# Where SyncE issues the setup transfers: ahead of or behind the first unit's stack loads, in a two-layer adaLN attention and mixture-of-experts kernel

### Which function is being tuned?

```
x = L0_attn_x                                   # (32, 256, 128)
for layer in (0, 1):
    sa, ca, ga, sb, cb, gb = modulation(silu(c) @ wmod)   # per sequence; |ga|, |gb| kept >= 0.25
    h = layernorm(x) * (1 + ca) + sa
    q, k, v = h @ Wq, h @ Wk, h @ Wv            # 16 heads of 8
    scores = q k^T / sqrt(8)  (+ slopes * (key - query) in layer 0)
    x = x + ga * (softmax(scores) @ v) @ Wo
    h = layernorm(x) * (1 + cb) + sb
    x = x + gb * moe(h)                         # top 2 of 16 experts, (+ shared expert in layer 1)
```

### Which lines change?

SyncE calls its `setup()` at step -10 instead of step -4. Between the two lies step -7, the `stack_rows` of unit 0, so its four loads are now issued behind the setup's waits and transfers; nothing else on any engine changes place.

```diff
                     stack_rows(u)
                     if u.no in (B, B + 1, B + 2):
                         no_bias(u)
-                if step == SETUP + 10:
+                if step == SETUP + 4:
                     setup()
                 for half, store, rows in ((0, 15, 18), (1, 23, 26)):
                     u = at(step, store)
```

### What does the profiler show before the change?

One profiled execution on the slowest core, in us unless ns is written; L12 is line 12 of the kernel. 1 busy time (PEld: TensorE's weight loads), 2 busy tenths in 40 slices (PEclk: granted clock), 3 DMA queues, 4 the chain that ended last, 5 costly groups with the idle time before them and its releaser, 6 DMA issues.

```text
span 1688.1 us, 45414 instructions
## 1 busy us (share of the span) xinstructions
PE 1352.2 (80%) x14409; PEld 836.2 (50%) x14409; DVE 1300.2 (77%) x3854; ACT 1087.5 (64%) x2558; POOL 1011.3 (60%) x1416
## 2 busy tenths in 40 slices
PE   2788888888888878888998889989899868875531
PEld 1244444455555545555555555655555535544531
DVE  5689898778887897889988898989878857744431
ACT  1388787677677767777777667776777656642321
POOL 1223335733584777577866777576756782686563
PEclk9999999899999989999999999999999979987766
DMA  4766675567677777777667667776767756656763
GB/s 103 171 161 162 143 160 134 154 151 173 158 186 170 177 173 181 191 174 170 178 168 184 151 152 181 186 178 161 189 163 194 196 159 153 170 166 174 219 196 96
DMA packets 447672, 283.04 MB, mean 168 GB/s; under 512 B 33772, under 2 KB 436750, under 8 KB 447438
## 3 DMA queue, kind: packets, MB, share of 16 engines
q1 hardware_dynamic: 412334, 237.12, 57.1%
q0 software_dynamic: 16384, 33.59, 7.2%
q10 hardware_dynamic: 18720, 9.44, 1.9%
HBM read 171.75 MB, written 108.18 MB: 166 GB/s over the span
## 4 chain that ended last, share of the span: by engine, by line
POOL 26%; PE 24%; DVE 23%; issue 17%; DMA 5%; ACT 3%; SPq 2%; POOLq 0%; DVEq 0%; ACTq 0%
DVE mx L1657 10%; POOL slot_dram L696 8%; PE ps_job L1109 5%; POOL y_in L717 5%; PE ps_s L1243 3%; PE ps_q L1082 3%; DMA h_blk<-slot_dram 2%; POOL ln_rs L662 2%; POOL qk_part L743 2%; POOL qk_rest L739 2%; DMA k_stk<-part_dram 2%; PE ps_q L1065 1%; POOL x L729 1%; PE ps_q L1097 1%; PE ps_job L1130 1%
## 5 line engine op out<-in xcount | busy, mean ns | idle before, releaser
L1657 DVE TENSOR_REDUCE mx<-ps_s 128x2 f32<-128x512 f32 x1024 | 655.9, 683 | 102.0 <-PE ps_s L1243 100.4
L894 ACT ACTIVATE prob<-ps_st 128x512 f32<-128x512 f32 x1024 | 557.0, 595 | 90.0 <-PE ps_st L1249 87.4
L1243 PE MATMUL ps_s<-k_stk,q_stk 51*128 51x256 bf16 x2048 | 358.9, 281 | 127.1 <-DVE mx L1657 68.2
L1249 PE MATMUL ps_st<-q_stk,k_stk 53*128 53x256 bf16 x2048 | 353.2, 280 | 6.5 <-ACT prob L894 6.2
L1109 PE MATMUL ps_job<-prob,v_ext 128*32 128x256 f32 x4096 | 291.5, 404 | 27.7 <-issue 10.5
L1243 PEld LDWEIGHTS ps_s<-k_stk,q_stk 51*128 51x128 bf16 x2048 | 141.3, 96 | 321.9 <-DVE mx L1657 197.4
L696 POOL DMA_INDIRECT slot_dram<-h_row,slot x256 | 255.7, 999 | 71.0 <-issue 64.8
L717 POOL DMA_INDIRECT y_in<-y_dram,slot x224 | 222.4, 993 | 79.7 <-issue 51.7
L836 ACT ACTIVATE o_sb<-ps_job 128x256 f32<-128x256 f32 x256 | 97.1, 379 | 174.2 <-PE ps_job L1109 170.7
L1109 PEld LDWEIGHTS ps_job<-prob,v_ext 128*32 128x32 f32 x4096 | 116.7, 113 | 132.8 <-issue 36.8
L739 POOL TENSOR_TENSOR qk_rest<-qk_f,qk_part 128x512 f32<-128x512 f32 x64 | 74.6, 1165 | 157.7 <-ACT qk_part L927 157.4
(11 more groups left out here) (206 smaller groups left out, 2640.4 us busy)
## 6 DMA issues: line engine op xcount, KB each, us to landing
w_q<-in_we SPq DMA_DIRECT2D x376, 128.0 KB
h_blk<-slot_dram SPq DMA_DIRECT2D x50, 512.0 KB
part_dram<-qk_part SPq DMA_DIRECT2D x128, 192.0 KB
q_stk<-part_dram SPq DMA_DIRECT2D x128, 192.0 KB
k_stk<-part_dram SPq DMA_DIRECT2D x128, 192.0 KB
y_dram<-y_sb SPq DMA_DIRECT2D x46, 512.0 KB, 3.3
part_dram<-qk_part SPq DMA_DIRECT2D x128, 128.0 KB
mod_in<-row_dram SPq DMA_DIRECT2D x64, 192.0 KB
```

Of the source, the lines that this page charges most:

```text
L894: sc.activation(prob[:, (k ^ 1) % 8, :], ps_st[k % 2][:], ACT.Exp).then_inc(exp_done, 1)
L1243: mm = pe.matmul(ps_s[j % 2][:, t * S:(t + 1) * S], q_stk[us.tri][r0:r0 + R_BIAS, hp, t * P:(t + 1) * P], k_stk[us.tri][r0:r0 + R_BIAS, hp ...
L1249: mm = pe.matmul(ps_st[k % 2][:, t * S:(t + 1) * S], k_stk[ut.tri][r1:r1 + R_MAX, hp, t * P:(t + 1) * P], q_stk[ut.tri][r1:r1 + R_MAX, hp, ...
L1657: dve.tensor_reduce(mx[:, hp // 4, :, 4 * par + hp % 4], ps_s[j % 2][:].rearrange("p (t s) -> p t s", s=S), AX_X, ALU.max).then_inc(max_do ...
```

### What were the times without the change?

| what | value |
|---|---|
| median of 3 executions | 1696.31 us |
| lowest, highest | 1690.38, 1699.63 us |
| the profiled execution, its own time | 1690.38 us |
| its span in the trace | 1688.1 us |
| PE busy | 1352.2 us (80%) |
| DVE busy | 1300.2 us (77%) |
| ACT busy | 1087.5 us (64%) |
| POOL busy | 1011.3 us (60%) |
| mean granted TensorE clock | 0.93 |

### What did the forecast say?

The prediction took PE and DVE steps in fixed order to carry any fill delay to the end: unit 1 starting 10.0 us late gave 1696.3 + 10.0 = 1706.3 us, predicted as 1706, between 1698 and 1714.

### Faster or slower?

Change in run time: +0.6%.

The changed kernel took 1700.38 us (median of 20 executions, 1688.98 to 1716.47), the kernel before 1690.08 us (median of 20, 1680.56 to 1699.63). The ratio is 1.006, with a 95% interval of 1.0038 to 1.0082: slower by 10.1 us on 1690, between 6.4 and 13.9. The spans of the two profiled executions are 1701.2 and 1688.1 us, 13.1 us apart.

The account below looks back on a forecast made before the run.

Parts of the forecast that it names:

- the setup would still end near 55 us: SyncE's setup in the fill: still ends at about 54.99 us, with unit 0's four stack loads moved behind it.
- room in a queue that is lacking: SyncE's setup: its waits are for DVE and for room behind the 3 MB of x, the 5.27 us issue.
- unit 0's scores start 12.9 us late: PE in the fill: unit 0's scores start near 61.5 instead of 48.63 us.
- the landing of the stacks: Unit 0's stack loads: 1.9 us to issue, then landed 4.6 us later, as unit 1's did.
- unit 0's stretch on TensorE is 15.0 us: PE between unit 0's and unit 1's scores: 15.0 us, so unit 1 can start at 76.5 us.
- the 2.93 us wait before unit 1 goes away: PE before unit 1: its stack has landed by 69 us, so the old wait goes; unit 1 starts 10.0 us late.
- a shift of the whole pipeline is not given back: All later work hangs on PE and DVE steps in fixed order, so the 10.0 us stay: 1706.3 us.
- The way in which the kernel might not have become slower: SyncE's x loads get through some 3 us earlier, next units' DMA waits shrink as much: about 4 us left, 1700 us.

### Why was the prediction right?

The main cause: the four loads that bring the queries and keys of the first sequence (unit 0's stacks) from DRAM stood in SyncE's single instruction stream behind a setup that ends at 55 us, above all behind a 3 MB load of x, so TensorE stood for 14.05 us before its first scores. Two things are taken off on the way to the next sequence (unit 1): the 2.93 us that TensorE used to wait before it, and 0.5 us by which unit 0's own stretch was shorter. The 10.7 us that were left went through to the end: 1700.38 us against 1690.08, ratio 1.006 (1.0038 to 1.0082), or 10.1 us.

Step by step:

- That the setup would still end near 55 us, and the stacks be issued then: forecast 54.99, issued at 54.96 us. The bias store of the setup waits for VectorE until 43.0 us in every order of SyncE's stream that was run. The x load then takes 4.73 us to issue and the next small transfer, a 24 KB readback, 5.27 us. The evidence that those 5 us belong to the x load: with only x put behind the stacks, the same small readback took 0.30 us and the next transfer behind x got 5.1 us extra; with VectorE held 13.4 us longer while the pipeline fills, in the first 60 us, the readback came 9.5 us behind the end of x's issue and took 0.31 us. That it is room in a queue that is lacking, as the prediction put it, fits this but was not observed itself. The Trainium skill, page "DMA: Bandwidth & Descriptors", section "Issuing engines are not separate DMA queues", says that the time a sequencer spends to start a DMA is usually small relative to the DMA itself. For the readback behind the x load this trace differs: 5.27 us of issue for a transfer that had landed after 9.4 us. With VectorE held it agrees better: 0.31 us of issue, landed after 1.8 us.
- That unit 0's scores start 12.9 us late, at 61.5 us: measured 62.75, 14.1 us late. The term that was short is the landing of the stacks, taken as 4.6 us behind the last issue from the loads of unit 1; here it was 5.9 us (56.82 to 62.75). Why it was longer stays open. Two things differ from the loads that it was taken from: the transfers ahead of the stacks were still on their way (the readback landed only at 58.2 us, where in the kernel before it had landed at 57.6, ahead of the loads issued from 60.04), and the stores of the next unit's parts were issued right behind them (56.86) and not 2 us later.
- That unit 0's stretch on TensorE is 15.0 us and the 2.93 us wait before unit 1 goes away: measured 14.5 us (62.75 to 77.27), with no wait. Unit 1's stacks were issued 4.7 us later than before (64.76 against 60.04), not about 2, since they wait for the stores of unit 1's parts, which now stand behind unit 0's stacks; that cost nothing, since they were wanted only at 77.27. The two errors in size, 1.2 us too little and 0.5 too much, partly cancel: 10.7 us late where 10.0 was forecast.
- That a shift of the whole pipeline is not given back: this was only argued from the fixed order of steps, and the runs support it. The table has every kernel that was run, its starts and times in us later than the kernel before. The landmark is VectorE's copy of the block owners, at 283 us (first group) and 818 us (fourth) in the kernel before.

| kernel | first scores of unit 1 | landmark at 283 us | at 818 us | time, by the ratio (interval) | difference of medians |
|---|---|---|---|---|---|
| the change | 10.7 | 11.4 | 13.0 | 10.1 (6.4 to 13.9) | 10.3 |
| stacks behind setup's waits for VectorE, x load behind them | 3.9 | 5.4 | 4.7 | 3.2 (0.3 to 6.1) | 3.0 |
| stacks behind all of setup but the x load | 6.0 | 5.9 | 10.3 | 8.9 (4.4 to 13.5) | 7.4 |
| all of setup ahead also of the storing of unit 0's parts | 14.4 | 14.1 | 17.3 | 13.7 (8.4 to 18.9) | 13.6 |
| VectorE held 13.4 us in the fill, SyncE's order untouched | 11.4 | 11.3 | 12.4 | 15.0 (9.5 to 20.6) | 11.9 |

- In all five, the shift of unit 1 lies inside the interval of the time, and the landmark at 283 us has it within 1.5 us. VectorE's row shows that the late start is paid, whoever makes it, and not the order of the transfers in itself. Each column of starts is from one trace for each kernel, and at 818 us the shifts have drifted by up to 4.4 us against those at 283; no run says why.
- The way in which the kernel might not have become slower (SyncE let through 3 us earlier for lack of the stacks in the queue, and later waits for stacks that shrink by as much) did not come. The issue behind x took 5.27 us in both kernels, the setup's last issue ended 0.1 us earlier (54.85 against 54.99), and from 100 us on TensorE's waits for stacks add up to 8.1 us against 8.8.
- The predicted 1706 us is 6 us above the measured 1700.38, although the difference was sized well. The sum was built on 1696.31 us, a median of three executions; twenty gave 1690.08. That the forecast 10.0 us meets the measured 10.1 so closely is luck: the interval is 7.5 us wide, and the traces have 10.7.

How much of the shift is the x load, and how much the waits? The runs take it apart in three steps. With the stacks only behind the setup's waits for VectorE, unit 0 started 1.7 us late and unit 1 3.9 us. With the setup's waits for its own stores and its readbacks ahead of the stacks as well, 4.2 and 6.0 us. With the x load ahead too, which is the change, 14.1 and 10.7 us. So the x load ahead of the stacks accounts for 10.0 of the 14.1 us at unit 0's start, and for 4.7 of the 10.7 at unit 1's. It is not a pure split, since an x load that is issued later delays unit 1's stacks: in the first two of these runs TensorE waited 5.53 and 5.13 us for them instead of 2.93.

### What carries over to other kernels?

A bulk load that nobody needs soon should be issued behind the small loads that the next engine waits for, and the price of the wrong order is read from the queue's own timeline: not only the load's own issue, but also the long issue of whatever transfer came right behind it (5.27 us for 24 KB here). It should not come later than that either: with the x load behind the first stacks, but some 4 us later than in the kernel before, the long issue fell on the second sequence's stores, and that sequence started 6.0 us late. In a software pipeline like this one, whose engines all walk one fixed order of steps, a late first step was a late last step: find the first start that moved, take off the old wait that it swallows, and the rest is the forecast for the total. Placing a stream's waits late matters as much as placing its transfers early: 6 us in which the DMA engines could have moved the stacks (share 0.86 before, 0.10 after) went unused because the instruction stream stood in a wait that had nothing to do with them.

### What did the runs show beyond that?

The executions of one kernel spread as widely as the change is large, and the spread goes with TensorE's mean granted clock: of the 21 executions of the changed kernel, the profiled one included, the fastest took 1688.98 us at a mean clock of 0.945, the slowest 1716.47 us at 0.925. The correlation between time and clock is -0.89 over all 21, and -0.87 without the slowest. For the kernel before it is -0.75 over the 18 executions that three of the experiments were compared with. Which of the two drives the other, the runs do not show. In the profiled executions of both kernels the granted clock is 1.00 up to 200 us, so it has no part in the 10.7 us of the fill, and 0.94 to 0.95 from 200 to 400 us. That makes the starts of the first 300 us (10.7 and 11.4 us) a better measure of the shift than the difference of two spans (13.1 us). A median of three out of such a spread was 6 us above the median of twenty.
